# Layer two's norm: square root on ScalarE and reciprocal on VectorE in place of a power on GpSimd, in a two-layer graph kernel on eight cores

## The chip, the cores and the metric

One Trainium2 chip; the program runs on 8 of its cores, and each core computes one of the eight batch elements with no traffic between them. The metric is the device time of the slowest core in microseconds (us), lower is better. Elsewhere the engines are called PE (TensorE: matmuls and transposes), DVE (VectorE), ACT (ScalarE), POOL (GpSimd) and SP (SyncE, which only issues DMAs here).

## The reference

```
# x: (8, 2048, 64) f32; adj: (8, 2048, 2048) f32; U: (2048, 16); w_scale: one number
# layer one
Ws  = 0.5 * (adj + adj^T)
K   = Ws * sigmoid(U @ U^T)
d   = rsqrt(max(K.sum(-1), 1e-12))
x1  = layernorm(x + w_scale * (d K d) @ x)         # over the 64 channels, eps 1e-5
# layer two
num = (adj + I) @ x1 ;  den = sum(adj + I, -1)
out = layernorm(x1 + num / den)                    # (t - mean) / sqrt(var + 1e-5)
```

The change touches only the last line: the factor 1 / sqrt(var + 1e-5) of layer two's norm. Layer one's norm stays as it is.

## The kernel before, in words

A core keeps its whole 2048 x 2048 adjacency in SBUF, in 16 blocks of 128 rows. The order of all steps is written out by hand, one list for each engine (PE_ORDER, ACT_ORDER, DVE_ORDER, POOL_ORDER); each engine works through its own list in order, and semaphores tie the lists together. An instruction that waits holds back all that stand behind it in its list.

**Layer one** fills about the first 82 us: loads, transposes, sigmoid gates on ACT, products into two accumulators. Its norm (lines 786 to 821) goes in eight parts: DVE makes mean and variance, POOL takes (var + eps) to the power -0.5 (line 914 is layer two's form of it, line 908 layer one's), DVE scales. ScalarE uses two functions in the whole kernel, Sigmoid (line 651 and 646, and once at the start in line 704) and Copy (all others).

**Layer two** works on the transposed result and in four pieces: PIECES = [(0, 0, G), (1, 0, 2), (1, 2, 3), (1, 3, G)] with G = 4. Piece 0 is one half of all rows (8 blocks, 128x512 elements), piece 1 a quarter (4 blocks, 128x256), pieces 2 and 3 an eighth each (2 blocks, 128x128). For each piece n:

- PE: the 16 matmul steps layer0.n to layer15.n (line 601), then, as soon as ACT has brought the result to SBUF, the transposes "out n" (line 611). In PE_ORDER the transposes of a piece stand some matmuls into the next piece: out0 after layer5.1, out1 after layer3.2, out2 after layer5.3, out3 at the very end.
- ACT: "out n" copies the finished product from PSUM to SBUF (line 685).
- DVE: "norm n" (lines 823 to 853): reciprocal of the denominator (L832), a reduction and three combining steps (L833 to L844), bn_stats (L847) and bn_aggr (L850) for every block, var + eps (L852), then subtracting the mean from the whole piece (L853, "centre" below).
- POOL: "second n" waits for L852 and takes the power (L914).
- DVE: "last n" waits for POOL and for the centre, and multiplies the piece by the factor (L859, "scale" below).
- Store: SP stores pieces 0 to 2 (line 958); ACT issues the store of piece 3 (line 690, act_store), the last thing in its list.

On DVE the order at the end is norm0 norm1 last0 last1 norm2 norm3 last2 last3: norms go in pairs ahead of their scales. On ACT it is y0 y1 out0 out1 out2 out3 store0, where y0 and y1 (line 680) are copies of layer one's product. The step `t.then_inc(...)` of one engine and `wait_ge` of another are all that passes between them; DVE also waits on its own semaphore ln2_step between dependent steps.

Of the kernel before, what the change touches and what calls it, by code (L numbers as in the profile page):

```python
# [12 lines left out]
P = 128  # L13
N, C, R = 2048, 64, 16
NB = N // P
# [151 lines left out]
def straight_slot(m, c):  # L167
# [47 lines left out]
    gate22 gate23 gate24 gate25 gate26 turn0.8 own2 gate27 turn1.5 turn1.6 turn1.7 turn1.4 turn0.3 turn0.6  # L215
    gate28 turn2.4 turn3.4 turn2.3 turn1.3 gate29 own3 turn2.8 turn2.7 turn2.5 turn2.6 own4 turn3.8 turn3.7
    turn3.6 turn3.5 gate30 turn4.7 turn4.5 gate31 own5 gate32 turn4.6 gate33 turn4.8 turn5.6 turn5.7 own6 gate34
    gate35 gate36 gate37 turn5.8 turn6.8 turn6.7 gate38 own7 gate39 turn7.8 own8 y0 y1 out0 out1 out2 out3
    store0
"""  # L220
DVE_ORDER = """
    move0 stat0 move3 move1 move2 strip0 strip1 k0 k1 stat1 strip2 k2 strip3 k3 strip4 degree0 k4 stat2 strip5
# [2 lines left out]
    degree3 strip22 k22 strip23 k23 strip24 strip25 k24 k25 strip26 k26 strip27 k27 degree4 strip28 strip29 k28  # L225
    k29 strip30 strip31 k30 k31 degree5 strip32 strip33 k32 k33 strip34 strip35 k34 k35 degree6 strip36 k36
    strip37 strip38 k37 k38 degree7 strip39 k39 degree8 center0 scale0 center1 center2 scale1 center3 scale2
    center4 scale3 center5 scale4 center6 scale5 center7 scale6 scale7 norm0 norm1 last0 last1 norm2 norm3 last2
    last3
"""  # L230
POOL_ORDER = """
    diagonal0 diagonal1 z0 diagonal2 z1 diagonal3 z2 diagonal4 diagonal5 z3 diagonal6 diagonal7 z4 diagonal8
    diagonal9 z5 diagonal10 diagonal11 z6 diagonal12 diagonal13 diagonal14 z7 diagonal15 z8 ones0 first0 first1
    first2 first3 first4 first5 first6 first7 second0 second1 second2 second3
"""

def steps(order):
# [80 lines left out]
def build(nc, x, v_in, w_in, u, w_scale, out):  # L318
    with ExitStack() as ctx:  # L319
        def sb(name, shape, dt=F32):  # L320
            return ctx.enter_context(nc.sbuf_tensor(name, shape, dt))
# [4 lines left out]
        def sem(name):  # L326
            return ctx.enter_context(nc.semaphore(name))
# [12 lines left out]
        minus_half = sb("minus_half", [P, NB])  # L340
        var = sb("var", [P, NB])
        rstd = sb("rstd", [P, NB])
        scale_sb = sb("scale_sb", [P, 1])
        last = sb("last", [P, NB])

# [72 lines left out]
        y2_out = sem("y2_out")  # L418
        yn2_ready = sem("yn2_ready")
        ln2_step = sem("ln2_step")  # L420
        var2_ready = sem("var2_ready")
        rstd2_ready = sem("rstd2_ready")
        x2_ready = sem("x2_ready")

# [257 lines left out]
        def act_y2(act, n):  # L682
            pair, q0, q1 = PIECES[n]
            act.wait_ge(piece_done, n + 1)
            act.activation(y2_sb[:, pair, q0 * P:q1 * P], y2_bank[n][:, 0:(q1 - q0) * P], ACT.Copy).then_inc(y2_out, 1)  # L685

        def act_store(act):
            piece = PIECES[-1]
            act.wait_ge(x2_ready, len(PIECES))
            act.dma_start(of_piece(out, piece), of_piece(out_sb, piece)).then_inc(out_stored, 16)  # L690
# [10 lines left out]
        def act_program(act):  # L701

            act.wait_ge(const_made, 2)
            act.activation(rden[:, 0:1], ones[:, 0:1], ACT.Sigmoid)
            act_stack(act, 0)
            act.wait_ge(const_made, 1)
            for kind, what in ACT_STEPS:
                if kind == "stack":
                    act_stack(act, *what)
                elif kind == "gate":  # L710
                    act_gate(act, *what)
                elif kind == "y":
                    act_y(act, *what)
                elif kind == "out":
                    act_y2(act, *what)
                elif kind == "store":
                    act_store(act)
                else:
                    act_turn(act, (kind, what))


        def dve_setup(v):
            v.memset(row_parts[:, :, :], 0.0).then_inc(const_made, 1)
            v.memset(ones[:, :], 1.0).then_inc(const_made, 1)
            v.memset(minus_half[:, :], -0.5).then_inc(const_made, 1)
            v.wait_ge(ident_made, 2)
            v.tensor_copy(ident_b, ident[:, :]).then_inc(ident_made, 1)


            v.wait_ge(u_in, 16)  # L730
            for n, (first, end) in enumerate(U_PARTS):
                nat, rest = u_nat[:, first:end, :], u_rest[:, first:end, :]
                part = [u_parts[:, first:end, t, :] for t in range(3)]
                done = n * SPLIT_STEPS
                v.tensor_copy(part[0], nat).then_inc(u_split, 1)
                v.wait_ge(u_split, done + 1)
                v.tensor_tensor(rest, nat, part[0], ALU.subtract).then_inc(u_split, 1)
                v.wait_ge(u_split, done + 2)
                v.tensor_copy(part[1], rest).then_inc(u_split, 1)
                v.wait_ge(u_split, done + 3)  # L740
                v.tensor_tensor(nat, rest, part[1], ALU.subtract).then_inc(u_split, 1)
                v.wait_ge(u_split, done + 4)
                v.tensor_copy(part[2], nat).then_inc(u_split, 1)
                v.wait_ge(u_split, done + 5)

                for at, count in STACKS:
                    v.tensor_copy(cat["move"][:, first:end, at:at + count, :], u_parts[:, first:end, 0:count, :]).then_inc(u_split, 1)
# [75 lines left out]
        def dve_ln2(v, n):  # L823
            piece = PIECES[n]
            pair, q0, q1 = piece
            t, sq = of_piece(t2, piece), of_piece(sq2, piece)
            yn = yn2_bank[n][:, 0:(q1 - q0) * P].rearrange("p (n c) -> p n c", c=C)
            first, end = 2 * (pair * G + q0), 2 * (pair * G + q1)
            done = sum(ln2_steps(p) for p in PIECES[:n])
            v.wait_ge(yn2_ready, n + 1)  # L830
            products = yn[:, :, 1:C]
            v.reciprocal(of_piece(rden, piece), yn[:, :, 0]).then_inc(ln2_step, 1)  # L832
            v.tensor_reduce(of_piece(last, piece), products, AX.X, ALU.add, negate=True).then_inc(ln2_step, 1)  # L833
            v.wait_ge(ln2_step, done + 1)
            v.tensor_tensor(t[:, :, 0:C - 1], products,
                            of_piece(rden, piece).unsqueeze(2).to_broadcast([P, end - first, C - 1]), ALU.mult).then_inc(ln2_step, 1)
            v.wait_ge(ln2_step, done + 2)
            v.tensor_tensor(t[:, :, C - 1], of_piece(last, piece), of_piece(rden, piece), ALU.mult).then_inc(ln2_step, 1)

            v.wait_ge(ln2_step, done + 4)  # L840
            v.scalar_tensor_tensor(out=sq, in0=t, scalar=0.0, in1=of_piece(x1, piece), op0=ALU.max,
                                   op1=ALU.add).then_inc(ln2_step, 1)
            v.wait_ge(ln2_step, done + 5)
            v.scalar_tensor_tensor(out=t, in0=t, scalar=0.0, in1=sq, op0=ALU.min, op1=ALU.add).then_inc(ln2_step, 1)  # L844
            for b in range(first, end):
                v.wait_ge(ln2_step, done + 6)
                v.bn_stats(stats[:, b, :], t2[:, b, :]).then_inc(ln2_step, 1)  # L847
            for b in range(first, end):
                v.wait_ge(ln2_step, done + 6 + b - first + 1)
                v.bn_aggr(mean_var[:, b, :], stats[:, b, :]).then_inc(ln2_step, 1)  # L850
            v.wait_ge(ln2_step, done + 6 + 2 * (end - first))
            v.tensor_scalar(of_piece(var, piece), of_piece(mean_var, piece)[:, :, 1], EPS_LN, None, ALU.add).then_inc(var2_ready, 1)  # L852
            v.tensor_tensor(t, t, spread(of_piece(mean_var, piece)[:, :, 0]), ALU.subtract).then_inc(ln2_step, 1)  # L853

        def dve_ln2_scale(v, n):
            piece = PIECES[n]
            v.wait_ge(rstd2_ready, n + 1)
            v.wait_ge(ln2_step, sum(ln2_steps(p) for p in PIECES[:n + 1]))
            v.tensor_tensor(of_piece(out_sb, piece), of_piece(t2, piece), spread(of_piece(rstd, piece)),  # L859
                            ALU.mult).then_inc(x2_ready, 1)  # L860

# [46 lines left out]
            g.tensor_tensor(of_chunk(rstd, *LN1_PARTS[n]), of_chunk(var, *LN1_PARTS[n]), of_chunk(minus_half, *LN1_PARTS[n]),  # L908
                            ALU.pow).then_inc(rstd1_ready, 1)

        def pool_rstd2(g, n):
            piece = PIECES[n]
            g.wait_ge(var2_ready, n + 1)
            g.tensor_tensor(of_piece(rstd, piece), of_piece(var, piece), of_piece(minus_half, piece),  # L914
                            ALU.pow).then_inc(rstd2_ready, 1)

        def pool_program(g):
            g.memset(ident[:, :], 1.0).then_inc(ident_made, 1)
            g.wait_ge(ident_made, 1)
            g.affine_select(ident[:, :], ident[:, :], pattern=[[1, P]], compare_op=ALU.is_equal, fill=0.0,  # L920
                            base=0, channel_multiplier=-1).then_inc(ident_made, 1)
            g.wait_ge(ident_made, 2)
            g.wait_ge(const_made, 3)
            for kind, what in POOL_STEPS:
                if kind == "z":
                    pool_z(g, *what)
                elif kind == "diagonal":
                    pool_diagonal(g, *what)
                elif kind == "ones":
                    pool_ones(g)  # L930
                elif kind == "first":
                    pool_rstd1(g, *what)
                else:
                    pool_rstd2(g, *what)


        def sp_program(sp):
# [75 lines left out]
```

## Time and profile before

| | |
|---|---|
| time of three runs | 118.58, 119.1, 119.5 us; median 119.1 us |
| span of the profiled execution, slowest core (core 4) | 117.4 us |
| spans of the eight cores in it | 115.7 to 117.4 us |
| median less span | 1.7 us |
| busy share of the span | PE 89%, DVE 70%, ACT 44%, POOL 26% |

The span goes from the first to the last instruction of a core; the time of a run holds some more around it. The profiled execution's own time is not listed apart from the three runs, so its span stands with the median: 119.1 - 117.4 = 1.7 us around it. Times within the trace are counted from the start of core 4's span. PE is busy almost without a break until 111.4 us; what follows is the norm of the last piece and its store.

### The profile page before, as it was taken

What the parts mean: (1) busy time and instruction counts of PE and PEld (TensorE: products, weight loads), DVE (VectorE), ACT (ScalarE), POOL (GpSimd) and SP (SyncE); (2) the same over time, 40 slices, a digit from 0 to 9 for tenths busy, and PEclk for the clock granted to TensorE, in tenths of its full rate; (3) what the DMA queues carried; (4) which work ended last, traced back from release to release, by engine and by line L of the source; (5) the groups of instructions that cost most, each with busy time, mean ns of one, the idle gap of its engine ahead of it and who ended that gap; (6) DMA issues with size and microseconds to landing.
All of it is one profiled execution on the core that took longest, in us unless ns stands there. A gap on an engine that the chain in (4) does not pass through costs nothing.

```text
span 117.4 us, 2383 instructions; the slowest of 8 cores (115.7 to 117.4 us)
## 1 busy us (share of the span) xinstructions
PE 104.4 (89%) x790; PEld 64.2 (55%) x790; DVE 81.8 (70%) x298; ACT 51.6 (44%) x212; POOL 30.3 (26%) x62
## 2 busy tenths in 40 slices
PE   5938679989699999999999999999999999999910
PEld 4825464454454769545474743333566666689700
DVE  1699999949777499885866862127999002989871
ACT  5455595897666579238579674022000002010000
POOL 2000023240025005106037457103544100053121
PEclk9999999999999999999999999999999999999995
DMA  2799899999999999999982001400000000000301
GB/s 61 200 242 270 257 317 346 345 335 288 305 349 308 315 336 334 316 330 329 338 311 92 0 0 27 155 6 0 0 0 3 6 0 0 0 0 6 134 0 45
DMA packets 8220, 19.68 MB, mean 168 GB/s; under 512 B 1040, under 2 KB 2320, under 8 KB 8208
## 3 DMA queue, kind: packets, MB, share of 16 engines
q1 hardware_dynamic: 8064, 19.47, 53.0%
q8 instruction: 6, 0.10, 0.3%
q10 hardware_dynamic: 144, 0.07, 0.2%
q14 instruction: 6, 0.05, 0.1%
HBM read 19.01 MB, written 0.52 MB: 166 GB/s over the span
## 4 chain that ended last, share of the span: by engine, by line
PE 61%; DMA 12%; SPq 12%; DVE 6%; issue 4%; POOL 2%; POOLq 1%; DVEq 0%
PE acc L559 22%; PE acc L601 18%; DMA v_sb<-in_v 12%; SPq L942 11%; PE banks L577 9%; PE banks L542 7%; PE banks L551 2%; POOL rstd L914 2%; PE banks L588 1%; PE banks L611 1%; PE banks L570 1%; DVE k_sb L847 1%; PE banks L601 1%; DVE k_sb L772 1%; POOLq L319 1%
## 5 line engine op out<-in xcount | busy, mean ns | idle before, releaser
L559 PE MATMUL acc<-k_sb,z_sb 128*64 128x512 f32 x128 | 30.6, 603 | 0.0
L760 DVE TENSOR_TENSOR banks<-v_sb,banks 128x512 f32<-128x512 f32 (+3 forms) x36 | 20.8, 603 | 9.5 <-PE banks L542 9.3
L672 ACT ACTIVATE k_sb<-banks 128x256 f32<-128x256 f32 (+1 forms) x71 | 23.2, 355 | 8.1 <-PE banks L577 8.0
L651 ACT ACTIVATE k_sb<-banks 128x512 f32<-128x512 f32 (+3 forms) x36 | 17.9, 535 | 9.6 <-PE banks L551 8.4
L772 DVE SCALAR_TENSOR_TENSOR k_sb<-banks,k_sb 128x512 f32<-128x512 f32 (+3 forms) x36 | 20.9, 598 | 0.8 <-ACT k_sb L651 0.3
L601 PE MATMUL acc<-v_sb,u_both 128*64 128x256 f32 (+1 forms) x184 | 21.3, 389 | 0.0
L542 PE MATMUL banks<-ident,v_sb 128*128 128x128 f32 x120 | 17.9, 275 | 2.0 <-DVE k_sb L772 1.1
L601 PEld LDWEIGHTS acc<-v_sb,u_both 128*64 128x64 f32 x184 | 13.0, 137 | 7.6 <-issue 0.9
L542 PEld LDWEIGHTS banks<-ident,v_sb 128*128 128x128 f32 x120 | 13.7, 140 | 5.9 <-issue 3.0
L577 PE MATMUL banks<-ident,k_sb 128*128 128x128 f32 x113 | 16.4, 274 | 0.0
L672 ACT ACTIVATION_READ_ACCUMULATOR k_sb<-banks 128x1 f32 x71 | 15.7, 223 | 0.0
L559 PEld LDWEIGHTS acc<-k_sb,z_sb 128*64 128x64 f32 x128 | 7.9, 136 | 13.6 <-issue 11.6
L577 PEld LDWEIGHTS banks<-ident,k_sb 128*128 128x128 f32 x113 | 13.1, 141 | 2.3 <-issue 1.6
L551 PE MATMUL banks<-u_both 128*128 128x512 bf16 (+3 forms) x40 | 12.3, 350 | 2.2 <-DVE k_sb L772 1.2
L900 POOL TENSOR_TENSOR v_sb<-v_sb,ident 128x128 f32<-128x128 f32 x16 | 8.1, 513 | 20.1 <-DVE banks L760 20.1
L685 ACT ACTIVATE k_sb<-acc 128x512 f32<-128x512 f32 (+1 forms) x2 | 1.0, 490 | 21.0 <-PE acc L601 21.0
L887 POOL TENSOR_SCALAR d_sb<-deg 128x2 f32<-128x2 f32 (+1 forms) x9 | 2.0, 219 | 30.8 <-DVE deg L784 30.8
L914 POOL TENSOR_TENSOR rstd<-var,minus_half 128x2 f32<-128x2 f32 (+2 forms) x4 | 4.5, 1130 | 19.2 <-DVE var L852 19.2
L908 POOL TENSOR_TENSOR rstd<-var,minus_half 128x2 f32<-128x2 f32 x8 | 5.6, 697 | 11.9 <-DVE var L811 11.9
L551 PEld LDWEIGHTS banks<-u_both 128*128 128x128 bf16 x40 | 3.6, 98 | 8.9 <-DVE k_sb L772 3.9
L601 PE MATMUL banks<-v_sb,u_both 128*64 128x128 f32 x128 | 7.6, 274 | 0.0
L601 PEld LDWEIGHTS banks<-v_sb,u_both 128*64 128x64 f32 x128 | 7.0, 137 | 0.4 <-issue 0.2
(61 smaller groups left out, 94.4 us busy)
## 6 DMA issues: line engine op xcount, KB each, us to landing
v_sb<-in_v SPq DMA_DIRECT2D x21, 512.0 KB, 16.7
v_sb<-in_v SPq DMA_DIRECT2D x20, 256.0 KB, 7.6
k_sb<-in_w SPq DMA_DIRECT2D x2, 512.0 KB, 18.1
k_sb<-in_x SPq DMA_DIRECT2D x1, 512.0 KB, 3.3
v_sb<-in_v SPq DMA_DIRECT2D x2, 128.0 KB, 6.4
z_sb<-in_x SPq DMA_DIRECT2D x2, 128.0 KB, 10.9
z_sb<-in_x SPq DMA_DIRECT2D x1, 256.0 KB, 17.9
out_x<-k_sb SPq DMA_DIRECT2D x1, 256.0 KB, 2.0
```

Source lines behind the costliest of these rows:

```text
L542: t = pe.transpose(bank[:, q * P:(q + 1) * P], v_block(strip_first(m, c) + q, m), ident[:, :])
L551: pe.matmul(bank_of("gate", (s,))[:, 0:width], u_stat[:, m * P:(m + 1) * P], u_move[:, first * P:first * P + width], start=True, stop=True ...
L559: mm = pe.matmul(acc[C * h:C * (h + 1), pair, :], z_sb[:, place(m), :], k_row(m, 2 * pair + h), start=(m == 0), stop=True, skip_group_chec ...
L577: t = pe.transpose(bank[:, at:at + P], block_of_k(r, q), ident[:, :])
L601: mm = pe.matmul(y2_bank[n][C * h:C * (h + 1), at:at + (end - q) * P], z1[:, place(m), 0:C], v_two(m, q + h * G, end + h * G), start=(m == ...
L651: act.activation(strip(m, c), bank, ACT.Sigmoid).then_inc(gate_ready, 1)
L672: act.activation(dst, src, ACT.Copy, accum_out=row_parts[:, place(q), turned_slot(g):turned_slot(g) + 1]).then_inc(kt_kept, 1)
L760: v.tensor_tensor(out, rows, other, ALU.add).then_inc(s_ready, 1)
L772: v.scalar_tensor_tensor(out=dst, in0=both, scalar=0.5, in1=factor, op0=ALU.mult, op1=ALU.mult, accum_out=row_parts[:, place(m), slot:slot ...
L900: g.tensor_tensor(block, block, ident[:, :], ALU.add).then_inc(diag_added, 1)
L914: g.tensor_tensor(of_piece(rstd, piece), of_piece(var, piece), of_piece(minus_half, piece), ALU.pow).then_inc(rstd2_ready, 1)
L942: sp.dma_start(dst, src).then_inc(tile_in[t], 16)
```

## The change

After the change, layer two no longer uses POOL. ACT takes the square root of the variance, with eps as its bias from a small constant tile, straight from bn_aggr's output; DVE takes the reciprocal of it and then scales. DVE's step L852 (var + eps) goes. ACT's list gets one step "root n" behind each "out n", and a first square root "set0", whose result is not used, behind y1. On DVE each scale now follows directly on its norm.

```diff
 ACT_ORDER
-    ... gate39 turn7.8 own8 y0 y1 out0 out1 out2 out3
-    store0
+    ... gate39 turn7.8 own8 y0 y1 set0 out0 root0 out1
+    root1 out2 root2 out3 root3 store0
 DVE_ORDER
-    ... scale6 scale7 norm0 norm1 last0 last1 norm2 norm3 last2
+    ... scale6 scale7 norm0 last0 norm1 last1 norm2 last2 norm3
     last3
 POOL_ORDER
-    first2 first3 first4 first5 first6 first7 second0 second1 second2 second3
+    first2 first3 first4 first5 first6 first7
...
+        std = sb("std", [P, NB])
+        eps_ln = sb("eps_ln", [P, 1])
...
+        def act_first_root(act):
+            act.wait_ge(const_made, 4)
+            act.activation(std[:, 0:1], eps_ln[:, 0:1], ACT.Sqrt)
+
+        def act_root(act, n):
+            piece = PIECES[n]
+            _, q0, q1 = piece
+            act.wait_ge(ln2_step, sum(ln2_steps(p) for p in PIECES[:n]) + 6 + 4 * (q1 - q0))
+            act.activation(of_piece(std, piece), of_piece(mean_var, piece)[:, :, 1], ACT.Sqrt,
+                           bias=eps_ln[:, 0:1]).then_inc(std2_ready, 1)
...
 def dve_setup(v):
...
+            v.memset(eps_ln[:, :], EPS_LN).then_inc(const_made, 1)
...
 def dve_ln2(v, n):
...
-            v.tensor_scalar(of_piece(var, piece), of_piece(mean_var, piece)[:, :, 1], EPS_LN, None, ALU.add).then_inc(var2_ready, 1)
             v.tensor_tensor(t, t, spread(of_piece(mean_var, piece)[:, :, 0]), ALU.subtract).then_inc(ln2_step, 1)

         def dve_ln2_scale(v, n):
             piece = PIECES[n]
+            v.wait_ge(std2_ready, n + 1)
+            v.wait_ge(ln2_step, sum(ln2_steps(p) for p in PIECES[:n + 1]))
+            v.reciprocal(of_piece(rstd, piece), of_piece(std, piece)).then_inc(rstd2_ready, 1)
             v.wait_ge(rstd2_ready, n + 1)
-            v.wait_ge(ln2_step, sum(ln2_steps(p) for p in PIECES[:n + 1]))
             v.tensor_tensor(of_piece(out_sb, piece), of_piece(t2, piece), spread(of_piece(rstd, piece)),
                             ALU.mult).then_inc(x2_ready, 1)
...
-        def pool_rstd2(g, n):
-            piece = PIECES[n]
-            g.wait_ge(var2_ready, n + 1)
-            g.tensor_tensor(of_piece(rstd, piece), of_piece(var, piece), of_piece(minus_half, piece),
-                            ALU.pow).then_inc(rstd2_ready, 1)
```

## Rows read from the trace of the kernel before

**Rows 1.** Span and mean granted clock of the slowest core.
```profile
core 4: 117.4 us, clock 0.986
```

**Rows 2.** Window: length; busy (count) of PE, PEld, DVE, ACT, POOL; clock; DMA share, GB/s.
```profile
83.50:111.40 27.90, 27.90 (x312) 20.24 (x311) 18.81 (x100) 1.26 (x3) 6.95 (x8) 1.00 0.04 16
```

**Rows 3.** Timeline, piece 3's tail: start us, us, engine line op [idle before <-releaser].
```profile
113.73 0.30 DVE L850 BATCH_NORM_AGGREGATE k_sb<-k_sb 128x2 f32<-128x6 f32 x2
114.06 0.17 DVE L852 TENSOR_SCALAR var<-k_sb 128x2 f32<-128x2 f32 x1
114.14 0.29 DVE L853 TENSOR_TENSOR k_sb<-k_sb 128x128 f32<-128x128 f32 x1
114.31 0.70 POOL L914 TENSOR_TENSOR rstd<-var,minus_half 128x2 f32<-128x2 f32 x1 [2.19 <-DVE var L852]
114.34 0.31 DVE L859 TENSOR_TENSOR k_sb<-k_sb,rstd 128x128 f32<-128x128 f32 x1
115.04 0.29 DVE L859 TENSOR_TENSOR k_sb<-k_sb,rstd 128x128 f32<-128x128 f32 x1 [0.40 <-POOL rstd L914]
115.36 0.37 ACTq L690 DMA_DIRECT2D out_x<-k_sb  x1
```

**Rows 4.** ACT's groups by form over the span: count | busy, mean ns | idle.
```profile
L697 ACT ACTIVATE k_sb<-k_sb 128x128 bf16<-128x128 bf16 x1 | 0.3, 309 | 0.1
L704 ACT ACT_TABLE_LOAD x1 | 1.3, 1283 | 0.8 <-PEq L1006 0.8
L704 ACT ACTIVATE rden<-ones 128x1 f32<-128x1 f32 x1 | 0.2, 203 | 0.0
```

**Rows 5.** Timeline, piece 0 and the start of piece 1.
```profile
97.18 0.60 ACT L685 ACTIVATE k_sb<-acc 128x512 f32<-128x512 f32 x1 [15.22 <-PE acc L601]
...
102.99 0.63 DVE L850 BATCH_NORM_AGGREGATE k_sb<-k_sb 128x2 f32<-128x6 f32 x8
...
103.53 0.38 ACT L685 ACTIVATE k_sb<-acc 128x256 f32<-128x256 f32 x1 [5.75 <-PE acc L601]
...
103.73 0.69 DVE L853 TENSOR_TENSOR k_sb<-k_sb 128x512 f32<-128x512 f32 x1
103.91 2.01 POOL L914 TENSOR_TENSOR rstd<-var,minus_half 128x8 f32<-128x8 f32 x1 [12.63 <-DVE var L852]
...
104.29 0.44 PE L611 MATMUL banks<-ident,k_sb 128*128 128x128 f32 x2
...
104.77 0.18 DVE L832 RECIPROCAL rden<-banks 128x4 f32<-128x4 f32 x1 [0.35 <-PE banks L611]
```

**Rows 6.** Timeline, the end of piece 1 and the start of piece 2.
```profile
107.14 0.36 DVE L850 BATCH_NORM_AGGREGATE k_sb<-k_sb 128x2 f32<-128x6 f32 x4
...
107.55 0.28 ACT L685 ACTIVATE k_sb<-banks 128x128 f32<-128x128 f32 x1 [3.63 <-PE banks L601]
...
107.94 0.69 DVE L859 TENSOR_TENSOR k_sb<-k_sb,rstd 128x512 f32<-128x512 f32 x1
...
108.74 0.33 PE L611 MATMUL banks<-ident,k_sb 128*128 128x128 f32 x1
108.93 0.42 DVE L859 TENSOR_TENSOR k_sb<-k_sb,rstd 128x256 f32<-128x256 f32 x1 [0.30 <-POOL rstd L914]
...
109.27 0.16 DVE L832 RECIPROCAL rden<-banks 128x2 f32<-128x2 f32 x1
```

**Rows 7.** Timeline, the end of piece 2 and the start of piece 3.
```profile
110.84 0.30 DVE L850 BATCH_NORM_AGGREGATE k_sb<-k_sb 128x2 f32<-128x6 f32 x2
...
111.45 0.28 ACT L685 ACTIVATE k_sb<-banks 128x128 f32<-128x128 f32 x1 [3.63 <-PE banks L601]
...
111.78 0.33 PE L611 MATMUL banks<-ident,k_sb 128*128 128x128 f32 x1 [0.38 <-ACT k_sb L685]
112.15 0.17 DVE L832 RECIPROCAL rden<-banks 128x2 f32<-128x2 f32 x1 [0.61 <-PE banks L611]
```

**Rows 8.** DMA issues: KB each, median us from issue to landing.
```profile
out_x<-k_sb SPq DMA_DIRECT2D x1, 64.0 KB, 1.6
out_x<-k_sb ACTq DMA_DIRECT2D x1, 64.0 KB, 1.6
```

More of the change, by code:

```diff
@@ L217 @@
     turn3.6 turn3.5 gate30 turn4.7 turn4.5 gate31 own5 gate32 turn4.6 gate33 turn4.8 turn5.6 turn5.7 own6 gate34
-    gate35 gate36 gate37 turn5.8 turn6.8 turn6.7 gate38 own7 gate39 turn7.8 own8 y0 y1 out0 out1 out2 out3
-    store0
+    gate35 gate36 gate37 turn5.8 turn6.8 turn6.7 gate38 own7 gate39 turn7.8 own8 y0 y1 set0 out0 root0 out1
+    root1 out2 root2 out3 root3 store0
 """
@@ L227 @@
     strip37 strip38 k37 k38 degree7 strip39 k39 degree8 center0 scale0 center1 center2 scale1 center3 scale2
-    center4 scale3 center5 scale4 center6 scale5 center7 scale6 scale7 norm0 norm1 last0 last1 norm2 norm3 last2
+    center4 scale3 center5 scale4 center6 scale5 center7 scale6 scale7 norm0 last0 norm1 last1 norm2 last2 norm3
     last3
@@ L420, in build @@
         ln2_step = sem("ln2_step")
-        var2_ready = sem("var2_ready")
+        std2_ready = sem("std2_ready")
         rstd2_ready = sem("rstd2_ready")
@@ L715, in act_program @@
                     act_y2(act, *what)
+                elif kind == "root":
+                    act_root(act, *what)
+                elif kind == "set":
+                    act_first_root(act)
                 elif kind == "store":
@@ L930, in pool_program @@
                     pool_ones(g)
-                elif kind == "first":
+                else:
                     pool_rstd1(g, *what)
-                else:
-                    pool_rstd2(g, *what)
         def sp_program(sp):
```

## The prediction, made before the changed kernel ran

> **What bounds the kernel now.** I read the cores first. The slowest has a span of 117.4 us at a granted clock of 0.986 [rows 1]: the clock is at its upper level (2.4 GHz) for nearly the whole span, so it plays no part. Then the windows of layer two. From 83.5 to 111.4 us PE is busy 27.90 of 27.90 us, DVE 18.81, POOL 6.95, ACT 1.26 [rows 2]. So up to 111.4 us PE alone sets the end, and everything that DVE, POOL and ACT do for pieces 0 to 2 lies beside it, as long as ACT has each finished product copied when PE comes to its transposes. Last the timeline behind 111.4 us. PE's last product is copied by ACT at 111.45 us, turned by PE at 111.78, and DVE begins piece 3's norm at 112.15 [rows 7]. This last norm has no cover: every instruction of it is on the path, to the store issued at 115.36 us [rows 3], which lands 1.6 us later [rows 8].
>
> **The tail of piece 3, step by step.** Before: the last bn_aggr ends at 113.73 + 0.30 = 114.03. L852 runs from 114.06 for 0.17, to 114.23; POOL begins 0.08 later, at 114.31, and needs 0.70, to 115.01; 0.03 later DVE starts the scale at 115.04, which takes 0.29, and the store follows at 115.36 [rows 3]. The scale starts 1.01 us behind the last bn_aggr. Piece 2's scale, at 114.34, lies in POOL's shadow and costs nothing.
>
> After: two things start behind the last bn_aggr. DVE, without L852, starts the centre at once: 114.06 instead of 114.14, 0.29 long, to 114.35. ACT starts the square root. Its operation is not in the trace. The nearest row is the 128x1 ACTIVATE of L704, 203 ns, also a function read from the table and also out of SBUF [rows 4]. With 0.03 for the handoff it runs from 114.06 to 114.26, and 0.05 more for the handoff back (what ACT to PE takes: 111.45 + 0.28 = 111.73, PE at 111.78 [rows 7]) makes 114.31. The centre ends later than that, so the square root is hidden behind it. Then DVE: 0.02 to 0.03 between dependent steps, the reciprocal 0.17 (as L832 on 128x2 [rows 7]), from 114.37 to 114.54, and the scale at 114.56. That is 0.53 us behind the last bn_aggr in place of 1.01: a gain of 0.48 us. It can't be more, since centre, reciprocal and scale are DVE's own work.
>
> The other end: the longest small ACTIVATE out of SBUF in the trace takes 309 ns [rows 4], and the slowest handoff in the tail is 0.08 [rows 3]. With 0.08 + 0.31 + 0.08 the reciprocal starts at 114.50 and the scale at 114.69; the gain is 0.35. I take 203 ns, nearest in size, and keep 0.35 to 0.48.
>
> The Trainium skill (ScalarE: Activation LUTs, What ACT_TABLE_LOAD costs) prices an ACTIVATE whose bias is a pointer, as here, at about 280 ns and one without at 186 ns. By the former the root would end at 114.34, the tail's gain would be about 0.45, and with the delay of out1 below the whole gain 0.35 to 0.4.
>
> **ACT's queue, piece by piece.** "root n" stands ahead of "out n+1" in ACT's list, so PE's next transposes now wait for DVE's norm of the piece before. This is the added wait; behind it stand all copies, and PE waits for these.
>
> - Piece 0: bn_aggr ends at 102.99 + 0.63 = 103.62; the root runs 103.65 to 103.85. Out1, before at 103.53, starts behind it, and needs 0.38, to 104.25, plus 0.05. PE comes to these transposes at 104.29 [rows 5]. So it is met to within 0.02 us; with the slow values (0.08 + 0.31) PE would get it at 104.44, 0.15 late, and that would pass to the end in full.
> - DVE now scales piece 0 at once, where before POOL's 2.01 us power lay beside norm 1 and the scale came at 107.94 [rows 5, 6]. Centre 103.65 to 104.34 (0.69), reciprocal to 104.56 (0.2, a little over the 0.18 of 128x4), scale 0.69, to 105.27. Norm 1, before at 104.77, starts at about 105.29 [rows 5]. It lasts to its last bn_aggr 107.50 - 104.77 = 2.73 us [rows 5, 6], so to 108.02.
> - Root 1 runs 108.05 to 108.25. Out2, before at 107.55, goes to 108.53; PE wants it at 108.74 [rows 6]. Covered, 0.16 us left after the handoff.
> - DVE: centre 1 to 108.47 (0.42, as the scale of the same size), reciprocal to 108.67, scale to 109.11. PE's transposes for piece 2 end at 109.07, so norm 2 starts at 109.13; before, it waited for piece 1's scale and started at 109.27 [rows 6]. It is now 0.14 us early, and its last bn_aggr ends at 110.84 + 0.30 - 0.14 = 111.00 [rows 7].
> - Root 2 runs 111.03 to 111.23. Out3 starts at 111.45 as before [rows 7], 0.22 us to spare, and even the slow values (111.39) keep it.
> - Centre, reciprocal and scale of piece 2 end at 111.03 + 0.29 + 0.02 + 0.17 + 0.02 + 0.30 = 111.83; norm 3 starts at 112.15 [rows 7]. 0.3 us to spare, and no DVE work of piece 2 is left for the tail.
>
> **The rest.** The function's table: the only load in the trace takes 1.283 us, at the start, for Sigmoid and Copy together [rows 4]. A second one must come before the first Sqrt. It is set0 that causes it, and ACT is idle 15.22 us ahead of out0 [rows 5]: load plus first root, 1.5 us, is hidden; without set0 it would stand ahead of root 0 and still be mostly hidden, since out0 ends at 97.78. Four L852 and four POOL powers go, one small memset comes at the start, where DVE then waits for inputs: nothing on the path. The stores of pieces 0 and 2 leave SP about 3 us earlier, out of the last store's way; I cost that at nothing, as the last store's 1.6 us is short already.
>
> **Sum.** Gain 0.48 in the tail, 0 to 0.15 lost at out1: about 0.5 of 117.4 us, span 116.9. With the 1.7 us between span and median that is 118.6 us, 0.4% less. That is less than about 1%, what a measurement of this kernel can tell from no change.
>
> **Rivals.**
>
> A. The square root is dear and its wait bites. ACT's small instruction, with a bias operand, and the handoffs reach the slow values: tail gain 0.35, less 0.15 at out1: 0.2 net, 118.9 us. For it: the margin at out1 is 0.02 us. Against: the 203 ns row.
>
> B. The slower side: Copy needs the other table again. If the set loaded for Sqrt doesn't hold Copy, a 1.28 us load [rows 4] stands between every root and the next copy. Out1 would start at 103.85 + 1.28 = 105.13 and reach PE at 105.56, 1.27 late. Norm 1 starts at 106.04 and its bn_aggr ends at 108.77; root 1, load, out2: PE at 110.61, now 1.87 late. Norm 2 starts at 110.98, bn_aggr ends at 112.85, root 2 to 113.08, load, out3 at 114.36 instead of 111.45: 2.91 late. Less 0.48: 2.4 us slower, 121.5 us. It decides from one such reload on, as the one ahead of out3 alone puts it from 111.45 to 112.51. Against it: Copy ran after Sigmoid, and Sigmoid after Copy, many times over with one load in the whole span [rows 4]; that shows it for Sigmoid's set, not for Sqrt's.
>
> The Trainium skill (ScalarE: Activation LUTs, Table sets: the hidden batching unit) says that cheap functions such as copy are in every set; by that B can't happen, and the trace agrees as far as one load for Sigmoid and Copy goes. Its rules budget 2.7 us for each switch of sets, against 1.28 in the row. At set0 that too would be hidden; in B it would add up to 3 x 1.4 us.
>
> C. More than the tail's arithmetic: piece 2's store, before issued by SP behind its scale at 114.34 + 0.31 = 114.65 us [rows 3], shares the last 2 us with the last one. If that costs the last store 0.3 us, the gain is 0.8 and the time 118.3 us. Against: both stores of 64 KB land after 1.6 us, and the one of piece 2 began alone [rows 8].
>
> **Chances.** Forecast 0.66, A 0.17, B 0.07, C 0.06, something not seen 0.04. Forecast, A and C all lie within 1% of before (117.9 to 120.3). Faster by over 1% needs 1.2 us, more than the whole stretch that is changed can give; I leave 0.05 for it. Slower by over 1%: B and part of the unseen, 0.09. Within 1%: 0.86. The range: C and a little of the scatter of the runs (118.58 to 119.5) below, 118.0; A and the same scatter above, 119.4; only B and the unseen stay out.
>
> **What would show it.** In the profile after: one more table load, between about 82 and 97 us; none behind it. Sqrt of about 0.2 us directly behind each last bn_aggr, and ahead of out1. Out1 on ACT about 0.3 us later and no PE gap at its transposes. Scale of piece 0 at about 104.6, norm 1 at 105.2 to 105.3, norm 2 at 109.1. In piece 3 the scale starts 0.53 us behind the last bn_aggr, the reciprocal behind the centre and not behind ACT. It is wrong if a load stands between a root and a copy, if PE shows a gap above 0.1 us near 104.3, 108.7 or 111.5, or if the reciprocal is released by ACT.

## The result, and the profile after

The changed kernel takes 118.86 us against 119.55 us of the kernel before (medians of 20 runs each); the ratio is 0.9946 with an interval of 0.993 to 0.9962. By the ratio that is 0.65 us less, within 1%. The forecast was 118.6 us, a gain of 0.5 taken off 119.1 us, the median of three runs; twenty runs of the kernel before have a median of 119.55 us, so the forecast stood on a base 0.45 us too low. The slowest core's span is 116.9 us after 117.4 us [rows 1], and the profiled execution took 118.58 us, 1.7 us more than its span. An execution can fall into a slower state, with a lower granted clock on one die: the ratios here leave such executions out, and the one profile that was taken in it (the experiment "Piece 3 by POOL", 122.45 us) is read only from out0 on, where its eight cores agree to 0.02 us.

The core with the longest span is now core 0, which reached layer two 0.13 us earlier than core 4 did before (out0 at 97.05 against 97.18 us [rows 5]). So all that follows is read from out0 on. Timeline of the changed kernel, pieces 0 and 1 (start us, us, engine line operation):

```profile
81.86 1.28 ACT L692 ACT_TABLE_LOAD   x1
97.05 0.60 ACT L687 ACTIVATE k_sb<-acc 128x512 f32<-128x512 f32 x1 [13.69 <-PE acc L603]
...
103.52 0.31 ACT L698 ACTIVATE std<-k_sb,eps_ln 128x8 f32<-128x8 f32 x1 [5.88 <-DVE k_sb L869]
103.52 0.69 DVE L871 TENSOR_TENSOR k_sb<-k_sb 128x512 f32<-128x512 f32 x1
103.73 0.36 ACT L687 ACTIVATE k_sb<-acc 128x256 f32<-128x256 f32 x1
...
104.15 0.44 PE L613 MATMUL banks<-ident,k_sb 128*128 128x128 f32 x2
104.32 0.20 DVE L877 RECIPROCAL rstd<-std 128x8 f32<-128x8 f32 x1
...
105.16 0.17 DVE L851 RECIPROCAL rden<-banks 128x4 f32<-128x4 f32 x1
...
109.00 0.16 DVE L851 RECIPROCAL rden<-banks 128x2 f32<-128x2 f32 x1
```

Three things are to be seen. The second table load (81.86 us) lies behind y1, 15 us ahead of out0. Out1 starts 6.68 us behind out0 where it was 6.35 [rows 5]: it now stands behind root 0, and starts 0.10 us before root 0's recorded end (103.73 against 103.83). And PE's transposes of it start 7.10 us behind out0, where it was 7.11 [rows 5]: the delay costs PE nothing.

The tail of the changed kernel, same view:

```profile
111.31 0.28 ACT L687 ACTIVATE k_sb<-banks 128x128 f32<-128x128 f32 x1
...
113.59 0.30 DVE L869 BATCH_NORM_AGGREGATE k_sb<-k_sb 128x2 f32<-128x6 f32 x2
113.92 0.29 DVE L871 TENSOR_TENSOR k_sb<-k_sb 128x128 f32<-128x128 f32 x1
113.92 0.29 ACT L698 ACTIVATE std<-k_sb,eps_ln 128x2 f32<-128x2 f32 x1 [2.33 <-DVE k_sb L869]
114.32 0.17 DVE L877 RECIPROCAL rstd<-std 128x2 f32<-128x2 f32 x1
114.52 0.29 DVE L879 TENSOR_TENSOR k_sb<-k_sb,rstd 128x128 f32<-128x128 f32 x1
114.84 0.37 ACTq L704 DMA_DIRECT2D out_x<-k_sb  x1
```

Out0 to out3 is 111.31 - 97.05 = 14.26 us, before 111.45 - 97.18 = 14.27 [rows 5, 7]; the eight cores of both profiles have 14.26 to 14.28. Last bn_aggr to the store is 114.84 - 113.89 = 0.95 us, before 115.36 - 114.03 = 1.33 [rows 3]. So the trace gives 0.38 us, all of it in piece 3's tail, and to within 0.01 us on every core (1.33 to 1.34 before, 0.95 to 0.96 after).

Between the end of centre and root (both 114.21) and the reciprocal (114.32) there are 0.11 us. The chain of waits of the changed kernel shows what fills them (start us, us, what):

```profile
113.92 0.30 DVE k_sb L871
114.22 0.03 issue
114.25 0.02 DVEq L876
114.27 0.04 issue
114.32 0.18 DVE rstd L877
```

L876 is the second of the two waits ahead of the reciprocal, the one for the centre. It stands in DVE's queue (DVEq) as a step of its own, and only behind it does the reciprocal go out. The scale, with one wait, follows the reciprocal in 0.03 us (114.49 to 114.52).

### The profile page after: what moved, and what is told of

Its sections match the earlier page's. It is cut to its first block, busy times and chain, and to the rows that moved or that the text cites. A ratio compares the mean times of both kernels' runs of the same rounds, so it can differ in the third digit from the quotient of the medians.

```text
span 116.9 us, 2381 instructions; the slowest of 8 cores (115.5 to 116.9 us)
## 1 busy us (share of the span) xinstructions
PE 105.1 (90%) x785; PEld 65.6 (56%) x790; DVE 82.5 (71%) x299; ACT 53.9 (46%) x218; POOL 25.6 (22%) x58
## 4 chain that ended last, share of the span: by engine, by line
PE 67%; DMA 13%; SPq 12%; DVE 3%; issue 2%; ACT 0%; DVEq 0%
PE acc L561 22%; PE acc L603 18%; DMA v_sb<-in_v 13%; SPq L954 11%; PE banks L579 9%; PE banks L544 7%; PE banks L603 6%; PE banks L553 2%; PE banks L613 1%; PE banks L590 1%; PE banks L572 1%; DVE k_sb L791 1%; SPq L963 1%; DVE banks L779 0%; SPq L950 0%
## 5 line engine op out<-in xcount | busy, mean ns | idle before, releaser
L544 PE MATMUL banks<-ident,v_sb 128*128 128x128 f32 x120 | 18.8, 285 | 1.3 <-DMA v_sb<-in_v 0.7
L544 PEld LDWEIGHTS banks<-ident,v_sb 128*128 128x128 f32 x120 | 14.6, 147 | 4.5 <-issue 2.4
L553 PE MATMUL banks<-u_both 128*128 128x512 bf16 (+3 forms) x35 | 11.2, 360 | 2.6 <-DVE k_sb L791 1.4
L698 ACT ACTIVATE std<-k_sb,eps_ln 128x2 f32<-128x2 f32 (+2 forms) x4 | 1.2, 298 | 14.6 <-DVE k_sb L869 14.6
```

Of the source, the lines that this page charges most:

```text
L544: t = pe.transpose(bank[:, q * P:(q + 1) * P], v_block(strip_first(m, c) + q, m), ident[:, :])
L553: pe.matmul(bank_of("gate", (s,))[:, 0:width], u_stat[:, m * P:(m + 1) * P], u_move[:, first * P:first * P + width], start=True, stop=True ...
```

## The experiments

All ratios are to the kernel before, run beside each version on the same chip; the chips differ between experiments. In each profile I read out0 to out3 (what PE needs) and last bn_aggr to store (the tail). All times behind out0 are those of one core; the other seven agree to 0.02 us unless said otherwise.

**One wait ahead of the reciprocal.**

```diff
 def dve_ln2_scale(v, n):
             v.wait_ge(std2_ready, n + 1)
-            v.wait_ge(ln2_step, sum(ln2_steps(p) for p in PIECES[:n + 1]))
             v.reciprocal(of_piece(rstd, piece), of_piece(std, piece)).then_inc(rstd2_ready, 1)
             v.wait_ge(rstd2_ready, n + 1)
+            v.wait_ge(ln2_step, sum(ln2_steps(p) for p in PIECES[:n + 1]))
```

> The reciprocal waits for the square root alone; the wait for the centre stands ahead of the scale. Theory (the second wait costs 0.08 us, since one of two waits is taken by DVE's queue ahead of the instruction): the reciprocal starts 0.03 to 0.05 us behind the end of the centre and the root, where the changed kernel has 0.11; in piece 3 the scale starts 0.55 us behind the last bn_aggr instead of 0.63, and the time is 0.08 us under the changed kernel's, 0.46 under the kernel before by the trace. Rival (the gap is what a handoff from ScalarE to VectorE takes): the gap stays 0.11 in every piece, 0.63 us, no gain over the changed kernel.

Its timeline, piece 0 and the tail:

```profile
104.38 0.69 DVE L871 TENSOR_TENSOR k_sb<-k_sb 128x512 f32<-128x512 f32 x1
...
104.99 0.20 DVE L876 RECIPROCAL rstd<-std 128x8 f32<-128x8 f32 x1
...
114.46 0.30 DVE L869 BATCH_NORM_AGGREGATE k_sb<-k_sb 128x2 f32<-128x6 f32 x2
114.79 0.29 DVE L871 TENSOR_TENSOR k_sb<-k_sb 128x128 f32<-128x128 f32 x1
114.79 0.29 ACT L698 ACTIVATE std<-k_sb,eps_ln 128x2 f32<-128x2 f32 x1 [2.34 <-DVE k_sb L869]
115.12 0.17 DVE L876 RECIPROCAL rstd<-std 128x2 f32<-128x2 f32 x1
...
115.64 0.37 ACTq L704 DMA_DIRECT2D out_x<-k_sb  x1
```

The gap falls from 0.11 to 0.04 us, bn_aggr to store from 0.95 to 0.88 (0.88 to 0.89 over the cores), although the square root still releases the reciprocal. So the theory holds, and the handoff from ScalarE is not what takes 0.11. In piece 0, where root 0 is long done, the reciprocal even starts at 104.99, 0.08 before the centre ends at 105.07. Ratio 0.992 (0.9889 to 0.995): that is more than the 0.45 us of the trace, which would be 0.9963; this is taken up below.

**The same two waits, swapped.**

```diff
+            v.wait_ge(ln2_step, sum(ln2_steps(p) for p in PIECES[:n + 1]))
             v.wait_ge(std2_ready, n + 1)
-            v.wait_ge(ln2_step, sum(ln2_steps(p) for p in PIECES[:n + 1]))
             v.reciprocal(of_piece(rstd, piece), of_piece(std, piece)).then_inc(rstd2_ready, 1)
```

> The two waits ahead of the reciprocal in the other order. Theory (DVE's queue takes the wait written last, the instruction the first): in piece 0, where the root ends long before the centre, the reciprocal now starts 0.03 us behind the centre instead of 0.11; in piece 3, where both end together, the gap stays near 0.11. Rival (two waits always cost 0.11, whatever their order; or the handoff does): piece 0 keeps 0.11.

Its timeline, piece 0 and piece 3:

```profile
104.86 0.69 DVE L871 TENSOR_TENSOR k_sb<-k_sb 128x512 f32<-128x512 f32 x1
...
105.58 0.20 DVE L877 RECIPROCAL rstd<-std 128x8 f32<-128x8 f32 x1
...
115.27 0.29 DVE L871 TENSOR_TENSOR k_sb<-k_sb 128x128 f32<-128x128 f32 x1
115.66 0.17 DVE L877 RECIPROCAL rstd<-std 128x2 f32<-128x2 f32 x1
```

Piece 0: centre ends 105.55, reciprocal 105.58, 0.03 us, where the changed kernel has 104.21 and 104.32. Piece 3: 115.56 to 115.66, still 0.10, and the tail stays at 0.95. Piece 1 goes as piece 0 does: 0.04 us (109.60 to 109.64), where the changed kernel has 0.10 (108.34 to 108.44). So it isn't the number of waits but which of them ends last: the one written last costs the queue's step, the one written first doesn't. In piece 3 both end together, and the order is of no use; the chain there again holds a step of 0.02 us for the wait written last (DVEq L876, at 115.60), now the one for the square root.

**Old order on DVE.**

```diff
-    ... norm0 last0 norm1 last1 norm2 last2 norm3
+    ... norm0 norm1 last0 last1 norm2 norm3 last2
     last3
```

> Square roots and reciprocals as changed, but DVE's list in the order of before: norm0 norm1 last0 last1 norm2 norm3 last2 last3. Theory (order and shorter wait only pay together, since POOL's 0.70 us no longer hides piece 2's scale): behind norm 3 stand reciprocal and scale of piece 2, about 0.5 us, ahead of piece 3's; the store is issued about 0.5 us later than in the changed kernel, 0.1 us later than before, and the ratio to before is 1.000 to 1.003. Rival (the order is indifferent, the gain comes from leaving GpSimd alone): the ratio is that of the changed kernel, 0.995.

Its timeline, tail:

```profile
115.76 0.29 DVE L871 TENSOR_TENSOR k_sb<-k_sb 128x128 f32<-128x128 f32 x1
115.97 0.16 DVE L877 RECIPROCAL rstd<-std 128x2 f32<-128x2 f32 x1
116.16 0.29 DVE L879 TENSOR_TENSOR k_sb<-k_sb,rstd 128x128 f32<-128x128 f32 x1
116.37 0.16 DVE L877 RECIPROCAL rstd<-std 128x2 f32<-128x2 f32 x1
116.56 0.29 DVE L879 TENSOR_TENSOR k_sb<-k_sb,rstd 128x128 f32<-128x128 f32 x1
```

The tail is 1.16 us: 0.21 more than in the changed kernel, not 0.5 more, and 0.17 less than before. I had the mechanism and missed the size. Piece 2's reciprocal and scale put 0.40 us (115.97 to 116.37) ahead of piece 3's reciprocal. But the first of them, its waits long met, starts 0.08 us before the centre ends (116.05), and the changed kernel has its 0.11 us gap in this place anyway: 0.40 - 0.08 - 0.11 = 0.21. The ratio is 0.9969 (0.9937 to 1.0002), where 1.000 to 1.003 was expected, and can't decide between the two. Of the 0.38 us the square root and reciprocal alone bring 0.17, and the order on top of them 0.21. With POOL's power in piece 3 that order brings nothing, as the next experiment shows.

**Piece 3 by POOL.** Pieces 0 to 2 as changed; in piece 3 L852's step and the power of before.

```diff
 ACT_ORDER
-    root1 out2 root2 out3 root3 store0
+    root1 out2 root2 out3 store0
 POOL_ORDER
-    ... first6 first7
+    ... first6 first7 second3
```

> Pieces 0 to 2 as in the changed kernel, piece 3 by var + eps and POOL's power as before. Theory (the whole gain is in piece 3's tail): from the last bn_aggr to the scale 1.01 us again, ratio to before 0.999 to 1.001. Rival (some of the measured 0.65 us comes from elsewhere, the earlier stores or the quiet POOL beside the products): faster than before by 0.1 to 0.3 us, ratio 0.997 to 0.999.

Its timeline, tail:

```profile
117.02 0.30 DVE L870 BATCH_NORM_AGGREGATE k_sb<-k_sb 128x2 f32<-128x6 f32 x2
117.35 0.17 DVE L873 TENSOR_SCALAR var<-k_sb 128x2 f32<-128x2 f32 x1
...
117.60 0.69 POOL L940 TENSOR_TENSOR rstd<-var,minus_half 128x2 f32<-128x2 f32 x1 [23.06 <-DVE var L873]
118.32 0.29 DVE L885 TENSOR_TENSOR k_sb<-k_sb,rstd 128x128 f32<-128x128 f32 x1 [0.61 <-POOL rstd L940]
118.64 0.37 ACTq L705 DMA_DIRECT2D out_x<-k_sb  x1
```

bn_aggr to store is 1.32 us (1.32 to 1.34 over the cores), the tail of before, and out0 to out3 14.27. The trace finds no gain in pieces 0 to 2. The ratio is 0.9971 (0.9943 to 0.9999), which just leaves 1 outside and lies in the rival's range, not in the theory's; this too is taken up below.

**Copies ahead of roots on ACT.**

```diff
-    ... out0 root0 out1
-    root1 out2 root2 out3 root3 store0
+    ... out0 out1 root0
+    out2 root1 root2 out3 root3 store0
```

> As changed, but on ScalarE out1 ahead of root0 and out2 ahead of root1, so that no copy of pieces 1 and 2 waits for VectorE. Theory (the added wait on ScalarE is just covered at out1: in the changed kernel all cores need 14.27 us from out0 to out3, as before): out1 0.3 us earlier, out0 to out3 still 14.27 us, tail 0.95 us from the last bn_aggr to the store, no gain over the changed kernel. Rival (the wait bites a little): out0 to out3 under 14.22 us and a gain of the difference.

Out1 starts 6.35 us behind out0 again, out0 to out3 is 14.27, the tail 0.95. The added wait on ACT costs nothing. Ratio 0.9961 (0.9922 to 1.0).

**One more root ahead of out1.** Piece 0's root is taken twice, the second into a tile that nothing reads any more.

```diff
-    ... out0 root0 out1
+    ... out0 root0 spare0 out1
```

> The changed kernel with a second square root of piece 0 between root0 and out1, its result unused; it moves out1 back by 0.2 us. Theory (out1 is met with next to nothing to spare, and PE alone sets the end there): out1 starts 6.89 us behind out0 instead of 6.68, PE's transposes come about 0.2 us later, and out0 to out3 grows from 14.27 to 14.4 to 14.5 us; tail unchanged. Rival (there is slack that the trace does not show): 14.27.

Its timeline:

```profile
97.15 0.60 ACT L687 ACTIVATE k_sb<-acc 128x512 f32<-128x512 f32 x1 [13.69 <-PE acc L603]
...
103.84 0.28 ACT L696 ACTIVATE var<-k_sb,eps_ln 128x8 f32<-128x8 f32 x1
104.03 0.36 ACT L687 ACTIVATE k_sb<-acc 128x256 f32<-128x256 f32 x1
...
104.44 0.44 PE L613 MATMUL banks<-ident,k_sb 128*128 128x128 f32 x2
...
111.60 0.28 ACT L687 ACTIVATE k_sb<-banks 128x128 f32<-128x128 f32 x1
```

Out1 is 6.88 us behind out0, 0.20 later; PE's transposes are at 7.29, 0.19 later; out0 to out3 is 14.45, on the eight cores 14.44 to 14.45, so 0.17 to 0.18 later. The margin was under 0.03 us, and what goes beyond it passes on in full.

**A switch of tables between root 2 and out3.** A Sigmoid of one column, its result unused, stands between them.

```diff
-    root1 out2 root2 out3 root3 store0
+    root1 out2 root2 back0 out3 root3 store0
...
+        def act_back(act):
+            act.activation(rden[:, 0:1], ones[:, 0:1], ACT.Sigmoid)
```

> As changed, with a Sigmoid of one column, whose result is not used, between root2 and out3: it forces one load of the gates' table ahead of out3 and one of the root's table behind it. Theory (one load costs 1.28 us and is on the path only ahead of out3): out0 to out3 grows from 14.27 to about 15.6 us (1.28 for the load, 0.2 for the Sigmoid, less 0.1 of slack); the second load hides beside norm 3; tail unchanged at 0.95; 1.3 us slower than the changed kernel, 0.9 to 1.0 slower than before, ratio 1.008. Rival (a switch costs 2.7 us with a drain behind it): out0 to out3 near 17 us and a ratio near 1.02.

Its timeline:

```profile
112.39 0.29 ACT L701 ACTIVATE std<-k_sb,eps_ln 128x2 f32<-128x2 f32 x1 [2.52 <-DVE k_sb L874]
112.71 1.28 ACT L695 ACT_TABLE_LOAD   x1
...
114.00 0.20 ACT L695 ACTIVATE rden<-ones 128x1 f32<-128x1 f32 x1
114.11 0.26 ACT L687 ACTIVATE k_sb<-banks 128x128 f32<-128x128 f32 x1
114.39 1.28 ACT L701 ACT_TABLE_LOAD   x1
```

Out0 to out3 is 15.56 to 15.58 us on all cores, 1.3 more; the second load lies beside norm 3; the tail stays 0.95. Ratio 1.0063 (1.0029 to 1.0097): slower than before. One load ahead of out3 more than undoes the change, which is rival B's mechanism at the size of its row. The load follows the root by 0.03 us, the Sigmoid follows the load by 0.01, and out3 starts 0.11 behind the Sigmoid's start.

**Without set0.**

```diff
-    ... y0 y1 set0 out0 root0 out1
+    ... y0 y1 out0 root0 out1
```

> The changed kernel without set0, the early square root; the load of the root's table then comes with root0. Theory (the load needs no semaphore, so ScalarE makes it directly behind out0, in its idle time): a load of 1.28 us right behind out0, root0 not delayed, out0 to out3 14.27, tail 0.95. Rival (the load waits together with root0): root0 1.28 us late, out1 with it, and out0 to out3 above 15.4.

Its timeline on ACT:

```profile
96.67 0.60 ACT L687 ACTIVATE k_sb<-acc 128x512 f32<-128x512 f32 x1 [15.21 <-PE acc L603]
97.29 1.28 ACT L698 ACT_TABLE_LOAD   x1
...
103.15 0.31 ACT L698 ACTIVATE std<-k_sb,eps_ln 128x8 f32<-128x8 f32 x1 [4.58 <-DVE k_sb L869]
```

The load waits for nothing: it runs right behind out0, though the root that needs it waits until 103.15 us. Out0 to out3 is 14.27, the tail 0.95. Here set0 buys nothing.

**Roots without bias.** One wait as above, and the four roots without the bias operand; eps is left out of layer two's norm.

```diff
-            act.activation(of_piece(std, piece), of_piece(mean_var, piece)[:, :, 1], ACT.Sqrt,
-                           bias=eps_ln[:, 0:1]).then_inc(std2_ready, 1)
+            act.activation(of_piece(std, piece), of_piece(mean_var, piece)[:, :, 1], ACT.Sqrt).then_inc(std2_ready, 1)
```

> One wait ahead of the reciprocal, and the four square roots without the bias operand, which leaves eps out of layer two's norm. Theory (the bias operand costs the root 0.09 us, as set0 without it takes 0.20 and the roots with it 0.29): roots of 0.20 us; in piece 3 the root then ends before the centre and the reciprocal starts 0.08 us before the centre's end, as in piece 0 of the kernel with one wait; 0.80 us from the last bn_aggr to the store instead of 0.88. Rival (the longer time is that of a longer or strided read, 128x2 out of mean_var): 0.29 us as before, 0.88.

Its timeline, tail:

```profile
115.17 0.20 ACT L698 ACTIVATE std<-k_sb 128x2 f32<-128x2 f32 x1 [2.33 <-DVE k_sb L868]
115.17 0.29 DVE L870 TENSOR_TENSOR k_sb<-k_sb 128x128 f32<-128x128 f32 x1
115.41 0.17 DVE L875 RECIPROCAL rstd<-std 128x2 f32<-128x2 f32 x1
```

The root takes 0.20 us in place of 0.29, so the bias operand costs 0.09. The reciprocal follows the root's end (115.37) by 0.04 and so starts 0.05 us before the centre ends (115.46). bn_aggr to store is 0.79 to 0.80, against 0.88 with the bias: once the second wait is gone, the bias operand is on the path. In piece 0 out1 starts 6.58 us behind out0, 0.10 earlier than with the bias. Ratio 0.9939 (0.9906 to 0.9971).

**The kernel before against itself.**

> The kernel before, unchanged, against itself: how far a ratio of this kernel strays where nothing differs. Theory (the trace explains 0.38 us, and what the ratios show beyond it, about 0.3 us in the changed kernel and in the one with the last piece by POOL, is scatter of the first 97 us): a ratio between 0.997 and 1.003, its interval about as wide as 0.003 to each side. Rival (the comparison is exact and the changed kernel gains something that the trace of layer two does not show): 1.000 with an interval under 0.001 to each side.

0.9983, interval 0.9946 to 1.002, as expected: with ten or so runs of a version a ratio is good to 0.0025 to 0.004 to each side.

**The changed kernel once more, and the version that the runs point to** (one wait, copies first).

> The changed kernel once more, on the same chip and in the same call as the next one. Theory: out0 to out3 14.27 us, last bn_aggr to store 0.95 us, and 0.38 us under the kernel before in every profile; the ratio within 0.0035 of 0.9968. Rival (something beyond the trace of layer two helps): the ratio again near 0.9946 with 0.9968 outside its interval.

> The version that the runs point to: one wait ahead of the reciprocal, and copies ahead of roots on ScalarE. Expected: out0 to out3 14.27, 0.88 us from the last bn_aggr to the store, 0.45 us under the kernel before and 0.07 under the changed one; ratio to before about 0.996, by measurement not to be told from the changed kernel. Rival (the reordering on ScalarE delays root 1 and with it norm 2): out0 to out3 above 14.3.

The changed kernel gives 1.0004 (0.9971 to 1.0037), with 14.27 and 0.95 us in its profile. The ratio is 0.0036 from 0.9968, just outside the 0.0035 that was expected, and on the far side from the first comparison; its rival, 0.9946 again, falls. The other gives 0.9963 (0.9938 to 0.9988), with 14.27 and 0.88. Its rival falls too. By the trace it is 0.07 us better than the changed kernel; the ratios can't tell the two apart.

## Why the prediction came out as it did

- **PE alone sets the end up to the last product: right.** Out0 to out3 is 14.27 us in all kernels that leave it alone, and moves only where ACT's copy comes late.
- **The added wait on ACT: right in its result, but two errors cancel in it.** Root 0 was to take 0.20 us, with out1 behind its end: 103.85, 6.67 us behind out0. Out1 starts at 6.68. But the root takes 0.31 us, and out1 starts 0.10 before its end, which the sum did not count; without the bias operand the same overlap brings out1 to 6.58. With the long root and no overlap PE would have lost about 0.1 us. That it lost nothing was luck in this step. The margin of 0.02 us at out1 was real: another 0.20 us of work passed to the end as 0.17 to 0.18.
- **Norms 1 and 2: the same luck.** Norm 1 was to start 8.11 us behind out0 (105.29) and does (105.16 - 97.05). But the scale ahead of it starts 7.50 behind out0, where the sum had about 7.40, late by the gap at the reciprocal, and norm 1 starts 0.08 before the scale ends (105.24), where the sum had it 0.02 behind. Norm 2 starts at 11.95, as predicted (109.13), but 0.09 before the end of piece 1's scale (109.09) and not on PE's transposes alone; with one wait, where the scale is earlier, it is at 11.92.
- **The square root: one size wrong.** 0.20 us was taken from an instruction without a bias operand; with it the root takes 0.29, and it ends together with the centre (114.21) and not, as forecast, 0.09 ahead of it. That ACT does not release the reciprocal, one of the prediction's signs, thus stands on a tie. In the changed kernel this cost nothing: in piece 0 the root ends 0.38 us before the centre and the gap to the reciprocal is the same 0.11. The Trainium skill (ScalarE: Activation LUTs, What ACT_TABLE_LOAD costs) gives 93 ns for such an operand, and the runs agree: 0.29 against 0.20.
- **The tail: right mechanism, a term left out.** Predicted were 0.53 us from bn_aggr to scale, measured 0.63. The step "DVE: 0.02 to 0.03 between dependent steps" failed for the reciprocal: it has two waits, and the one written last is taken in the queue, which makes 0.11. Taking it away gives 0.04 and a tail shorter by 0.07. So the gain of the tail was 0.38 us, not 0.48. Nor was 0.48 a ceiling, as "it can't be more" had it: DVE's steps overlap where their waits are met, and with one wait and no bias operand the tail is 0.79 to 0.80 us, 0.54 under that of before. The price of the second wait was visible in no row of before, where the wait written last (for the centre) was long met when POOL's result came.
- **The table, rival B: right to leave it out.** One second load, hidden, none between root and copy. The rule of the Trainium skill (ScalarE: Activation LUTs, Table sets: the hidden batching unit) that cheap functions are in every set held for Copy: it ran behind three square roots without a load. The 2.7 us that the Trainium skill (the same page, Rules for kernel authors) budgets for each switch did not show: a forced switch cost 1.28 us for the load and 0.2 for the function, 1.31 together on PE's path (14.27 to 15.58).
- **Rival A** had the slow root nearly right (0.31, measured 0.29) and its handoffs wrong: 0.08 each, measured 0.03 to the root and, with one wait, 0.04 from it. Its tail gain of 0.35 lies nearer to the measured 0.38 than the forecast's 0.48, but for another reason, the gap of the second wait; its loss of 0.15 at out1 did not come. **Rival C** finds nothing: store to the end of the span is 1.94 to 2.06 us on every core of all profiles, with the other stores near or far.
- **What stays open.** 0.38 us would be a ratio of 0.9968. The first comparison gives 0.9946 and leaves it just outside (0.9962); the second, 1.0004, holds it. The kernel before against itself gave 0.9983 with 0.0037 to each side. So a timed change of 0.65 us beside a forecast of 0.5 confirms little: the mechanism is confirmed by the trace. Out0 falls between 95.5 and 98.9 us from core to core and run to run (the profile of piece 3 by POOL aside), far more than the effect. The mean span of all eight cores, over the same executions as the ratios, scatters less than the slowest core (standard error of a difference 0.06 to 0.09 us). Against the kernel before beside it:

| version | mean span, difference in us | from the trace |
|---|---|---|
| before again | +0.03 | 0 |
| copies first | -0.37 | -0.38 |
| no bias, one wait | -0.48 | -0.54 |
| table switch | +0.94 | +0.92 |
| one wait | -0.77 | -0.45 |
| old order | -0.36 | -0.17 |
| piece 3 by POOL | -0.26 | 0 |
| changed again | -0.14 | -0.38 |
| one wait, copies first | -0.35 | -0.45 |

The first four ran on one chip and agree with the trace within 0.06 us. The next three, on a second chip, gain 0.2 to 0.3 us more than the trace says, the last two, on a third, 0.1 to 0.24 us less. A steady further gain of the change would show on all three and doesn't; but the remainders on the second chip are two to four times their errors, and their cause is open. From out0 to the store, and from the store to the end, the profiled executions leave no room for them, so I look for them ahead of layer two; no run takes that stretch apart, and this is argued, not shown. That the last wait of several goes to the queue is read from two orders of one pair.

## What to carry to other kernels

Look first for the stretch in which the engine that sets the pace has nothing left to do: here some 4 us of a 119 us kernel (111.4 us to the store) are all that this change could shorten, and of the four powers taken off GpSimd (4.5 us of its time) only the last, 0.70 us long, stood on the path. Put the replacing work on an engine that runs it beside work that is needed anyway: here the square root beside the centre, so that only the reciprocal is added to the path. Where an instruction needs two waits, write the one that ends last first, or give it only one.

## What the runs showed of the hardware

- Of two waits ahead of a VectorE instruction, the one written last costs about 0.08 us if it ends last (0.11 against 0.03); if the one written first ends last, it costs nothing.
- A VectorE instruction whose waits are met starts 0.08 to 0.09 us before its forerunner's recorded end, and a ScalarE copy 0.10 before that of the square root ahead of it.
- A bias operand makes a small ScalarE instruction 0.09 us longer (0.29 against 0.20).
- A table load took 1.28 us with 0.02 to 0.03 us ahead of it and 0.01 behind it, and it starts before the wait of the function that needs it (97.29 us, for a root at 103.15).
